# fc2's second half turned by VectorE from block loads, expert rows in 8 loads, tile 2's rows ahead of the later weights

**Profiler page.** How to read it: one execution, slowest core, us unless ns; L and a number is a source line. 1 busy time by engine, 2 the same in 40 slices (tenths; PEclk the granted TensorE clock), 3 DMA queues, 4 the chain that set the end, 5 groups by cost and what they waited for, 6 DMA issues and landing times.

```text
span 230.3 us, 3355 instructions
## 1 busy us (share of the span) xinstructions
PE 223.4 (97%) x1118; PEld 185.7 (81%) x1118; DVE 143.6 (62%) x237; ACT 110.1 (48%) x180; POOL 39.4 (17%) x43
## 2 busy tenths in 40 slices
PE   7899999999999999999999999999999999999993
PEld 7788798878888897788898878788888888889893
DVE  1666779998749849976679945354644493225222
ACT  3446875696556465238485523264466352222220
POOL 2929002212004440500001000000044431000000
PEclk9999999999999999999999999999999999999999
DMA  4499773436457211451050023000500002304102
GB/s 137 110 319 152 96 113 102 70 62 101 70 81 115 42 16 18 73 75 26 3 91 1 0 34 50 11 0 0 85 9 0 0 0 43 46 6 68 26 0 91
DMA packets 73031, 13.49 MB, mean 59 GB/s; under 512 B 69022, under 2 KB 72438, under 8 KB 73014
## 3 DMA queue, kind: packets, MB, share of 16 engines
q1 hardware_dynamic: 72006, 12.21, 30.5%
q0 software_dynamic: 480, 0.53, 1.5%
q10 hardware_dynamic: 528, 0.52, 0.8%
HBM read 10.11 MB, written 2.10 MB: 53 GB/s over the span
## 4 chain that ended last, share of the span: by engine, by line
PE 83%; DVE 4%; DMA 4%; issue 3%; ACT 2%; POOL 1%; POOLq 1%; DVEq 0%; SPq 0%
PE hid_ps L749 12%; PE hid_ps L751 12%; PE hid_ps L750 12%; PE acc L749 11%; PE acc L750 11%; PE acc L751 11%; DMA bias_raw<-in_L_cond_experts_b_dram 3%; PE acc L971 1%; PE acc L970 1%; PE acc L969 1%; DMA idx<-in_itok_B_dram 1%; PE pairs L754 1%; PE pairs L866 1%; PE pairs L865 1%; PE pairs L867 1%
## 5 line engine op out<-in xcount | busy, mean ns | idle before, releaser
L1163 ACT ACTIVATE hid_hi<-hid_ps 128x512 fp32r<-128x512 f32 x32 | 19.1, 597 | 56.2 <-PE hid_ps L751 56.2
L1359 DVE SCALAR_TENSOR_TENSOR hid_lo<-hid_ps,hid_hi 128x512 fp32r<-128x512 f32 x32 | 21.9, 686 | 31.7 <-ACT hid_hi L1163 31.7
L1158 ACT ACTIVATE hid_hi<-hid_ps,bias 128x512 fp32r<-128x512 f32 x32 | 22.1, 689 | 34.0 <-PE hid_ps L751 33.8
L1177 DVE TENSOR_TENSOR hid_lo<-hid,hid_hi 128x512 fp32r<-128x512 f32 x32 | 22.2, 694 | 12.1 <-ACT hid L1161 12.0
L749 PE MATMUL hid_ps<-res_hi,wi_hi 128*128 128x512 f32 x64 | 25.6, 400 | 0.3 <-DVE hid_lo L1359 0.2
L749 PE MATMUL acc<-hid_hi,fc_hi 128*128 128x512 f32 x64 | 25.6, 400 | 0.0
L749 PE MATMUL hid_ps<-res_hi,fc_hi 128*128 128x512 f32 x64 | 25.6, 400 | 0.0
L751 PE MATMUL hid_ps<-res_hi,fc_lo 128*128 128x512 f32 x64 | 25.4, 396 | 0.0
L750 PE MATMUL acc<-hid_lo,fc_hi 128*128 128x512 f32 x64 | 25.4, 396 | 0.0
L751 PE MATMUL acc<-hid_hi,fc_lo 128*128 128x512 f32 x64 | 25.4, 396 | 0.0
L750 PE MATMUL hid_ps<-res_lo,fc_hi 128*128 128x512 f32 x64 | 25.3, 396 | 0.0
(11 more groups left out here) (197 smaller groups left out, 443.0 us busy)
## 6 DMA issues: line engine op xcount, KB each, us to landing
out_dram<-out_tok SPq DMA_DIRECT2D x24, 64.0 KB, 2.0
raw<-in_L_cond_fc_w_dram SPq DMA_DIRECT2D x2, 512.0 KB, 6.8
raw<-in_L_cond_wi_dram SPq DMA_DIRECT2D x16, 64.0 KB, 2.3
raw<-in_L_cond_wo_dram SPq DMA_DIRECT2D x32, 32.0 KB, 2.0
x_tok<-in_x_dram SPq DMA_DIRECT2D x16, 64.0 KB, 2.3
x_tok<-x_tok SPq DMA_DIRECT2D x32, 32.0 KB, 2.0
x_tok<-in_x_dram ACTq DMA_DIRECT2D x1, 512.0 KB, 3.4
raw<-in_L_cond_weight_dram SPq DMA_DIRECT2D x2, 256.0 KB, 2.8
```

Source lines behind the costliest of these rows:

```text
L1158: fn(dst, hid_ps[:, arg % 2], ACT.Gelu, bias=bias_fc1(j)).then_inc(hid_hi_s, 1)
L1163: fn(dst, hid_ps[:, arg % 2], ACT.Relu).then_inc(hid_hi_s, 1)
L1177: return v.tensor_tensor(lo, whole, hi.bitcast(F32), ALU.subtract)
L1359: v.scalar_tensor_tensor(out=hid_lo[:, s], in0=hid_ps[:, arg % 2], scalar=0.0, in1=hid_hi[:, s].bitcast(F32), op0=ALU.max, op1=ALU.subtrac ...
```

**Old kernel.**

| what | value |
|---|---|
| time, median of 3 runs | 232.61 us (232.24 to 232.66) |
| profiled execution, its own time | 232.02 us |
| its span | 230.3 us |
| TensorE (PE) busy | 223.4 us, 97% |
| VectorE (DVE) busy | 143.6 us, 62% |
| ScalarE (ACT) busy | 110.1 us, 48% |
| DVE busy, tenths in 40 slices of 5.76 us | 1666779998749849976679945354644493225222 |
| DMA busy, tenths in the same slices | 4499773436457211451050023000500002304102 |
| loads of wo in blocks (32 KB each): SyncE's issue, median | 451 ns |
| the same loads: from issue to landing, median | 2.0 us |
| issue of the two loads of fc2_1, and of the first load behind them | 12.49 and 13.20 us; 13.71 us |

**Reference program.**

```python
x = x + einsum('bnh,boh->bno', x, weight[subject]) + bias[subject]                       # layer 0
h = relu(einsum('bsh,bha->bsa', x, W1[lang]) + b1[lang])                                 # layer 1, a = 64
x = x + layernorm(x + einsum('bsa,bah->bsh', h, W2[lang]) + b2[lang]) * gamma + beta
h = gelu(einsum('bnd,hd->bnh', x, fc1_w) + fc1_b)                                        # layer 2, h = 1024
shared = einsum('bnh,sh->bns', h, fc2_w) + fc2_b                                         # 192 outputs
own = einsum('bnh,bph->bnp', h, experts_w[expert]) + experts_b[expert]                   # 64 outputs
x = x + concatenate([shared, own], -1)
h = relu(einsum('bsd,fd->bsf', x, wi + lora_wi[subject]))                                # layer 3, f = 1024
x = x + einsum('bsf,df->bsd', h, wo + lora_wo[subject])
```

**Patch.**

`fc2_1` of batch 0 leaves the route over TensorE: SyncE loads it by 16 block loads of 32 KB, VectorE turns it in place, ScalarE and VectorE split it from `raw`. The turn and the split stand in the list at step 1. The bias transpose moves behind x1_feat, stats, centre and diag. The expert rows of batch 1 come in 8 loads in place of 32. The rows of tile 2 are loaded ahead of wi_1 and wo_1 in place of behind them, and wo_1's turn moves from step 16 to 17.

```diff
-WI_WO_AT = (8, "wi_0"), (11, "wo_0"), (14, "wi_1"), (16, "wo_1")
+WI_WO_AT = (8, "wi_0"), (11, "wo_0"), (14, "wi_1"), (17, "wo_1")
...
-            ("h1_lo", 0), ("l0", 0), ("l1b", 0), ("w_plain", fc1_0), ("w_hi", fc1_0), ("bias", 0), ("x1_feat", 0),
-            ("stats", 0), ("centre", 0), ("diag", 0), ("ln_out", 0), ("w_lo", fc1_0), ("x2_hi", 0), ("x_in", 1),
+            ("h1_lo", 0), ("l0", 0), ("l1b", 0), ("w_plain", fc1_0), ("w_hi", fc1_0), ("x1_feat", 0),
+            ("stats", 0), ("centre", 0), ("diag", 0), ("bias", 0), ("ln_out", 0), ("w_lo", fc1_0), ("x2_hi", 0), ("x_in", 1),
...
+    put(1, "fc2_turn", fc2_1)
+    for name in ("w_hi", "w_lo"):
+        put(1, name, fc2_1)
     put(2, "fc1_turn", fc1_1)
     for name in ("w_hi", "w_lo"):
         put(2, name, fc1_1)
-    for at, piece in ((0, fc2_0), (1, fc2_1)):
-        if at == 0:
-            put(at, "x2", 0)
+    put(0, "x2", 0)
+    for at, piece in ((0, fc2_0),):
         for name in ("w_plain", "w_hi", "w_lo"):
             put(at, name, piece)
...
-                source = ex_w[bass.ds(expert[b], 1)].rearrange("a (b r) (k a2 c) -> k a2 r (a b) c", r=BLOCK, k=CHUNKS, c=BLOCK)
-                parts = ex_blocks.rearrange("p (k b c) -> p k b c", k=CHUNKS, c=BLOCK)
-                for k in range(CHUNKS):
+                own = ex_w[bass.ds(expert[b], 1)].rearrange("a p h -> (a p) h")
+                parts = ex_blocks.rearrange("p (j n c) -> p j n c", j=CHUNKS, c=BLOCK)
+                for n in range((D - SHARED) // BLOCK):
                     for a in range(QUARTERS):
-                        sp.dma_start(parts[a * BLOCK:(a + 1) * BLOCK, k], source[k, a]).then_inc(blocks_loaded[1], 16)
+                        rows = own[n * BLOCK:(n + 1) * BLOCK, :].rearrange("r (j a c) -> a r j c", a=QUARTERS, c=BLOCK)
+                        sp.dma_start(parts[a * BLOCK:(a + 1) * BLOCK, :, n], rows[a]).then_inc(blocks_loaded[1], 16)
...
-            load_piece(PIECE_NO[(0, "fc2_1")])
+            parts = raw[:, SLOT[FC2_LATE]].rearrange("p (j b c) -> p j b c", j=CHUNKS, c=BLOCK)
+            sp.wait_ge(pair_full, PAIR_NO[("w_plain", (0, "w0"))] + 1)
+            for b in range(QUARTERS):
+                own = ex_w[bass.ds(expert[0], 1)].rearrange("a p h -> (a p) h")
+                rows = fc2_w[P + b * BLOCK:P + (b + 1) * BLOCK, :] if P + b * BLOCK < SHARED else own[P + b * BLOCK - SHARED:P + (b + 1) * BLOCK - SHARED, :]
+                for a in range(QUARTERS):
+                    sp.dma_start(parts[a * BLOCK:(a + 1) * BLOCK, :, b],
+                                 rows.rearrange("r (j a c) -> a r j c", a=QUARTERS, c=BLOCK)[a]).then_inc(fc2_loaded, 16)
             load_lora(0)
...
-            for piece in ("wo_0", "wi_1", "wo_1"):
+            load_piece(PIECE_NO[(0, "wo_0")])
+            load_x(2)
+            for piece in ("wi_1", "wo_1"):
                 load_piece(PIECE_NO[(0, piece)])
...
-                elif name == "ln_out" and arg + 2 < TILES:
-                    load_x(arg + 2)
+                elif stage == ("ln_out", 1):
+                    load_x(3)
...
+                elif name == "fc2_turn":
+                    dve.wait_ge(fc2_loaded, 16 * QUARTERS * QUARTERS)
+                    v.transpose(raw[:, SLOT[arg]], raw[:, SLOT[arg]]).then_inc(fc2_turned, 1)
```

More of the change, by code:

```diff
@@ L177 @@
 BLOCKS = [arg for name, arg in PLAN if name == "blocks_turn"]
-FC1_LATE = (0, "fc1_1")
+FC1_LATE, FC2_LATE = (0, "fc1_1"), (0, "fc2_1")
+FROM_RAW = FC1_LATE, FC2_LATE
 TURNED = [arg for name, arg in PLAN if name == "w_turn"]
@@ L306, in build @@
         fc1_loaded, fc1_turned = sem("fc1_loaded"), sem("fc1_turned")
+        fc2_loaded, fc2_turned = sem("fc2_loaded"), sem("fc2_turned")
         blocks_turned, blocks_diag = sem("blocks_turned"), sem("blocks_diag")
@@ L419, in build @@
         w0_blocks, ex_blocks = (raw[:, SLOT[(1, "w0")], n * K * D:(n + 1) * K * D] for n in (1, 0))
-        BLOCK_LOADS = {"w0": 16 * K * QUARTERS, "fc2_1": 16 * CHUNKS * QUARTERS}
+        BLOCK_LOADS = {"w0": 16 * K * QUARTERS, "fc2_1": 16 * QUARTERS * (D - SHARED) // BLOCK}
         def x_turned(t, k):
@@ L603, in load_piece @@
                     sp.wait_ge(pair_full, PAIR_NO[("w_plain", old)] + 1)
-                if SLOT[PIECES[n]] == SLOT[FC1_LATE]:
-                    sp.wait_ge(plain_lo, BY_DVE.index(FC1_LATE) + 1)
+                for late in FROM_RAW:
+                    if SLOT[PIECES[n]] == SLOT[late] and b == 0 and n >= PIECE_NO[(0, "wi_0")]:
+                        sp.wait_ge(plain_lo, BY_DVE.index(late) + 1)
                 what, _, half = name.partition("_")
@@ L1050, in _ @@
                         continue
-                    if arg == FC1_LATE:
-                        act.wait_ge(fc1_turned, 1)
+                    if arg in FROM_RAW:
+                        act.wait_ge(fc1_turned if arg == FC1_LATE else fc2_turned, 1)
                         source = raw[:, SLOT[arg]]
@@ L1219, in _ @@
                 elif name == "w_lo" and arg in BY_DVE:
-                    source = raw[:, SLOT[arg]] if arg == FC1_LATE else pair(("w_plain", arg))
+                    source = raw[:, SLOT[arg]] if arg in FROM_RAW else pair(("w_plain", arg))
                     dve.wait_ge(plain_hi, BY_DVE.index(arg) + 1)
```

**Forecast.** The prediction took TensorE, busy 97% of the span from about 21 us, as the bound. It added l1b's delay of 1.25 us to 232.6 us and predicted 233.7 us, range 231.5 to 234.7.

**Effect.** Slower: a run takes 1.0% more time than it did.

| | before | after |
|---|---|---|
| time, median of 6 runs each | 232.24 us (231.37 to 232.66) | 234.53 us (234.22 to 234.69) |
| span of the traced execution | 230.3 us | 232.9 us |
| TensorE (PE) busy in it | 223.4 us | 224.8 us |
| VectorE (DVE) busy in it | 143.6 us | 144.5 us |

The ratio is 1.0105, with a 95% interval of 1.0084 to 1.0126: the change costs 2.4 us (1.95 to 2.9). TensorE has eight instructions fewer (1110 in place of 1118) and is still busy for longer.

What follows compares the result with a forecast made beforehand.

Steps and rivals of the forecast that it cites:

- where it acts: At tile 1's l1b: VectorE's 1.24 us turn makes h_lo ready at 36.3 us, so l1b starts some 1.25 us later.
- what TensorE saves, and that it does not help: On TensorE: bias transpose saves 0.5 us, eight fc2_1 transposes about 0.95 us; TensorE, 1.45 us ahead, then waits for h_lo.
- behind l1b the work is the same, so the sum is 232.6 + 1.25: After tile 1's l1b: work unchanged, so its start some 1.25 us later is added to 232.6 us.
- the 16 loads are there by 23 us, and later turns bear SyncE's lag of 6 us: SyncE's fc2_1 loads: start at 12.5 us, 0.45 us each, 2 us to land; about 6 us lag seems borne later.
- The way to the other side: Ahead of hid_lo: VectorE turns fc2_1 in idle time, closing the gap, 231.3 us remain; chance of faster 0.28.
- the expert and tile 2 loads give nothing: Expert and tile 2 loads: they end no TensorE wait that counts, so no gain was assigned.

**Why the prediction was right in its direction, and what it left out.**

**Main cause.** The change made the kernel 2.4 us slower because VectorE's turn of fc2_1 (1.24 us) lengthened a chain that ends at tile 1's l1b. (l1b is the second product of layer 1; the chain runs over hid_lo, the fc2 turn, ScalarE's copy, the fc2 low part, the turn of fc1_1 and its low part, to h_lo, the low part of l1b's input.) TensorE stood still for 2.54 us, began l1b 0.96 us later than before the change, and then ran at half clock for 3.4 us, which cost another 1.6 us. With VectorE's turn left out and all loads kept, l1b started at 34.54 in place of 36.11 us and the clock stayed at full speed. With the gap filled by matmuls of zeros the clock stayed at full speed too, and 1.4 us came back in the trace (0.95 us by the ratio of all its runs). With fc2_1 back on TensorE and all else kept, the kernel took 231.30 us, 0.7 us less than before the change. The size of 1.6 us is read from single traced runs. Over all runs, five of six of the full change list a mean granted clock of 0.989 to 0.993, and none of the five with the gap filled is under 0.997. But the sixth run of the full change, 234.22 us, lists 1.000 and was only 0.3 us shorter than the median, and why is open.

**Right: where it acts.** The prediction put the loss at l1b, since the chain of the fc2 low part, h, hid_lo, fc1_1's turn, its low part and h_lo had no room in it. VectorE did idle once in it, 1.13 us ahead of fc1_1's low part, though the prediction says that it ran without a real gap; but it idled for ScalarE's copy, which is a part of the chain, so the sum holds. The prediction also saw that ScalarE's copy no longer runs beside hid_lo: the new route puts not 1.24 but 1.8 us between hid_lo and the fc2 low part (2.96 us from start to start, and 1.14 with fc2_1 back on TensorE). It gave 29.4 us for the start of the low part and 36.3 us for h_lo; the trace has 29.05 and 35.96. Both are 0.35 us early, and 0.3 us of that is from ahead of anything that was changed: the low part of tile 0's h began at 12.26 us, in the trace of before at 12.55. Without this head start, which is luck of the two traced runs, l1b would have come 1.25 us later than before, as the prediction had it.

**Right: what TensorE saves, and that it does not help.** The eight transposes and the 0.5 us of waiting for the bias rows came off, but TensorE only came earlier to its wait for h_lo. With fc2_1 back on TensorE, the parts that remain gave 0.7 us. 0.6 us of it was made where the bias transpose, which waited for its rows, no longer stands ahead of the stage x1_feat, near the 0.5 us that the prediction put on this move.

**The step that failed: behind l1b the work is the same, so the sum is 232.6 + 1.25.** The work is the same, but the clock is not. The prediction saw the wait ("nearly 3 us") and gave it no price beyond its length. A wait of 2.54 us was followed by 3.4 us at a granted clock of 0.5, and this term of 1.6 us was left out; it is larger than the one that was forecast. The median of before over all its runs, 232.24 us, with both terms gives 232.24 + 0.96 + 1.6 = 234.8 us, against 234.53 measured. Without the second it gives 233.2 us. So the forecast of 233.7 us (the sum itself is 233.85) is less near than it looks: it stands for a loss of 1.1 us over 232.61, and 2.4 us were measured. That 234.53 us still lies under the upper end of the range, 234.7, is luck, since no term of the prediction stood for a fall of the clock.

**The step that was too easy: the 16 loads are there by 23 us, and later turns bear SyncE's lag of 6 us.** Their issue took 11.9 us in all, 0.74 us each in place of 0.45. The last was issued at 23.5 us and landed 2.2 us later, at 25.7 us, so the turn at 26.68 us had 1.0 us to spare and not 4. The way to the other side that the prediction named, a turn in VectorE's idle time ahead of hid_lo (24.2 to 24.9 us), would have met loads that were not there. The lag was 10.4 us and not 6: the first load behind them was issued at 24.11 in place of 13.71 us. It was borne, but just so: VectorE waited 1.51 us for wi_1, and with the fc2 turn left out, 3.32 us for it, and then TensorE 0.87 us for tile 2's rows.

**The step that was wrong: the expert and tile 2 loads give nothing.** That was read from the kernel before, where no wait of TensorE ends with them, and with fc2_1 back on TensorE it holds: l1b and the late matmuls of layer 3 both come 0.7 us earlier than before, so nothing is gained in between. With 16 more loads in front it no longer holds: with the new route of fc2_1 alone, and tile 2's rows still behind wo_1, the kernel took 240.52 us, since VectorE waited 5.54 us and TensorE 3.35 us for these rows, and the clock fell again. The parts of the change are not separate: one makes the lag that another takes in. That it is the order of tile 2's rows that takes it in is read from the traces (in the full change they were issued from 61.2 us on, with the new route alone from 74.7 us on); it was not run by itself.

**What to carry to other kernels.**

Work taken off the busiest engine pays only if what replaces it does not lie in a chain that this engine is about to wait for; look for the producer that ends just as its consumer needs it (here h_lo at 34.92 us, l1b's weights at 35.04). Where a forecast has TensorE stand still for some microseconds, add what a lower clock would cost behind the gap (1.6 us here), and see whether the gap can be filled or split. More loads on a queue that issues without a pause push back every load behind them, so follow the lag to the load whose user has the least room.

**What the runs showed of the hardware that was not expected.**

- Gaps of 2.54, 2.55 and 3.35 us in TensorE's stream were each followed by the half clock; gaps of 1.34 and 0.87 us, with full work around them, were not. Behind the gap of 2.54 us the half clock was there with the first matmul. Behind the one of 2.55 us, which stood at the same place with the new route of fc2_1 alone, the first three matmuls of l1b (36.95 to 37.26 us) still came 0.12 to 0.19 us apart, and only then every 0.21 us. The lengths of the gaps alone do not tell when it comes.
- Matmuls of zeros kept the clock up: twenty instructions in 2.39 us, put into the gap of 2.54 us.
- A 32 KB load in runs of 128 bytes took SyncE 0.56 to 0.61 us to issue in the median, and 16 of them 11.9 us in all, where two whole loads had taken 1.2 us. The Trainium skill, "DMA: Bandwidth & Descriptors", section "Issuing engines are not separate DMA queues", calls the time to start a DMA usually small relative to the DMA itself. Here it is 0.6 against 2.7 us to landing, and it is the issue, paid one after the other, that delayed all the loads behind.
